# Two 16-head attentions rebuilt: 32-row score products, maximum folded into a transposed product, one unrolled pipeline

### Which function is being tuned?

```python
# cross-attention: x = x + xattn(layernorm(x), ctx, ctx); the maximum is taken before the mask
scores = jnp.einsum('bhqd,bhkd->bhqk', qp, kp)
scores = scores / math.sqrt(HD)
scores = scores * math.log(b)
scores = scores - jnp.max(scores, axis=-1, keepdims=True)
causal = jnp.triu(jnp.ones((t, t), bool), k=1)
scores = jnp.where(causal, -jnp.inf, scores)
num = jnp.exp(scores)
den = jnp.sum(num, axis=-1, keepdims=True) + 1.0
attn = num / den
out = jnp.einsum('bhqk,bhkd->bhqd', attn, vp)
...
# causal self-attention of the next stage, on nx = layernorm(layernorm(x))
qkv = nx @ Wqkv + bqkv
scores = jnp.einsum('bqhd,bkhd->bhqk', q, k) / jnp.sqrt(jnp.float32(HEAD_DIM))
scores = jnp.where(causal, scores, jnp.finfo(scores.dtype).min)
attn = jax.nn.softmax(scores, axis=-1)
out = jnp.einsum('bhqk,bhkd->bhqd', attn, v).reshape(B, S, D)
return out @ Wo + bo
```

### Which lines change?

Both attentions become one pipeline of 32 elements (16 cross, then 16 causal), written out without a hardware loop. Per element:

- The keys are spread by ScalarE instead of GpSimd, into `kmask` of 128 x (4 x 128): within each band of 32 rows (four heads) copy j keeps only the rows of the band's head j. The score product of four heads is then a product over the 32 rows of their band, two bands at a time in two PSUM banks.
- VectorE still takes the maxima (four reductions of 128 x 512). The maxima are transposed on TensorE (two transposes) and subtracted from the transposed queries in one 128 x 256 instruction; a row of `kmask` that is one carries the maximum into a second score product.
- That second product is made transposed (keys by queries), 16 products of 32 rows by 128 columns into banks that a bf16 product has filled with the mask. ScalarE takes the exponential straight from PSUM, and the result is what the product with the values needs. The 16 transposes, their four copies, the four subtractions and GpSimd's spreading and masking are gone.
- For the causal elements a bf16 product also puts the mask into the first scores, as before.
- The context is loaded by one transfer at the start, and GpSimd keeps only the layer norms' inverse roots.

```diff
-        X0, C0 = narrow(1, True), narrow(2, False)
-        NARROW = (-3, 3, 13, 16)
...
+BAND = P // G
...
+            sp.dma_start(ctx_all[:, :, :], a["ctx_1024"].rearrange("b r d -> r b d")).then_inc(L["ctx"], 16)
...
+            make(nc.gpsimd.memset(hidden_keys[:, :, :], 0.0))
+            make(nc.gpsimd.affine_select(out=hidden_keys[:, :, :], in_=hidden_keys[:, :, :], compare_op=ALU.is_ge, fill=NEG,
+                                         base=0, pattern=[[0, HG], [1, P]], channel_multiplier=-1))
...
+            make(nc.gpsimd.tensor_tensor(head_pair[:, :], head_of[:, 0:2 * HG], head_of[:, 2 * HG:4 * HG], ALU.add))
+            make(nc.gpsimd.tensor_tensor(head_in[:, :], head_pair[:, 0:HG], head_pair[:, HG:2 * HG], ALU.add))
+            make(nc.gpsimd.tensor_tensor(row_pair[:, :], ident[:, 0:2 * BAND], ident[:, 2 * BAND:4 * BAND], ALU.add))
+            make(nc.gpsimd.tensor_tensor(row_of[:, :], row_pair[:, 0:BAND], row_pair[:, BAND:2 * BAND], ALU.add))
...
+        values = [hb(f"values{p}", [P, H, BAND]) for p in range(3)]
+        kmask = [hb(f"kmask{p}", [P, HG, P]) for p in range(3)]
+        q_less = [hb(f"q_less{p}", [P, 2, P]) for p in range(2)]
+        peakw = [hb(f"peakw{p}", [P, 2 * P + BAND]) for p in range(2)]
...
+        NN = 2 * NB
+        SCORE_ORDER = (2, 3, 0, 1)
+        PEAK_ROW = (BAND // 2, BAND // 2 + 1, 0, 1)
...
+        def band(g):
+            return slice(BAND * g, BAND * g + BAND)
+        def peak_sides(p):
+            return peakw[p][:, 0:P], peakw[p][:, P + BAND // 2:2 * P + BAND // 2]
+        def pe_narrow(pe):
+            after_previous(pe, 1)
+            pe.wait_ge(L["ctx"], 16)
+            def scores(n, groups):
+                first = SCORE_ORDER.index(groups[0])
+                if n or first:
+                    pe.wait_ge(NS["peaks"], G * n + first)
+                if not cross(n):
+                    for g in groups:
+                        nc.tensor.matmul(bank[:, g % 2, :], ident16[:, :], future[:, :, :], start=True, stop=False)
+                if first == 0:
+                    pe.wait_ge(NS["q"], n + 1)
+                for g in groups:
+                    nc.tensor.matmul(bank[:, g % 2, :], qT[n % 2][band(g), :], kmask[n % 3][band(g), :, :],
+                                     start=cross(n), stop=True).then_inc(NS["score_ps"], 1)
+            def less_peak(n, groups):
+                if groups[0] == 0:
+                    pe.wait_ge(NS["less"], n + 1)
+                    if n:
+                        pe.wait_ge(NS["probs"], G * n)
+                else:
+                    pe.wait_ge(NS["probs"], G * n + 2)
+                for g in groups:
+                    nc.tensor.matmul(bank[:, 2 + g % 2, :], ident16[:, :], hidden_keys[:, :, :], start=True, stop=False)
+                for j in range(HG):
+                    for g in groups:
+                        mm = nc.tensor.matmul(quarters(2 + g % 2)[:, j, :], kmask[n % 3][band(g), j, :],
+                                              q_less[n % 2][band(g), j // 2, :], start=False, stop=j == HG - 1)
+                        if j == HG - 1:
+                            mm.then_inc(NS["less_ps"], 1)
+            for i in range(-3, NN + 2):
+                if element(i):
+                    pe.wait_ge(NS["peaks"], G * (i + 1))
+                    pe.wait_ge(NS["both"], min(i + 3, NN))
+                    for v, side in enumerate(peak_sides(i % 2)):
+                        mm = nc.tensor.transpose(quarters(4)[:, 2 + v, :], side, ident[:, :])
+                    mm.then_inc(NS["peakT_ps"], 1)
+                if element(i + 1):
+                    scores(i + 1, (2, 3))
+                if element(i):
+                    less_peak(i, (0, 1))
+                if element(i - 2):
+                    n = i - 2
+                    pe.wait_ge(NS["merged"], n + 1)
+                    nc.tensor.transpose(bank[:, 7, 0:P], merged[n % 2][:, :], ident[:, :]).then_inc(NS["mT_ps"], 1)
+                if element(i - 1):
+                    n = i - 1
+                    if n == 0:
+                        pe.wait_ge(NS["cleared"], 8)
+                    pe.wait_ge(NS["values"], n + 1)
+                    pe.wait_ge(NS["probs"], G * (n + 1))
+                    if n:
+                        pe.wait_ge(NS["headsT"], n)
+                    for h in range(H):
+                        mm = nc.tensor.matmul(quarters(6)[band(h % HG), h // HG, :], values[n % 3][:, h, :],
+                                              probs[n % 2][:, h, :], start=True, stop=True)
+                    mm.then_inc(NS["av_ps"], 1)
+                if element(i - 2):
+                    n = i - 2
+                    pe.wait_ge(NS["mT"], n + 1)
+                    if cross(n):
+                        mm = nc.tensor.matmul(bank[:, 7, 0:P], mergedT[n % 2][:, :], turned[:, X0_O, :], start=True, stop=True)
+                    else:
+                        nc.tensor.matmul(bank[:, 7, 0:P], mergedT[n % 2][:, :], c0_o[:, :], start=True, stop=False)
+                        mm = nc.tensor.matmul(bank[:, 7, 0:P], ones_row[:, :], c0_bo[0:1, :], start=False, stop=True)
+                    mm.then_inc(NS["out_ps"], 1)
+                if element(i + 2):
+                    n = i + 2
+                    pe.wait_ge(NS["both"], n + 1)
+                    if n:
+                        pe.wait_ge(NS["values"], n)
+                    own, other = bothT[n % 2][:, 0, :], bothT[n % 2][:, 1, :]
+                    if cross(n):
+                        nc.tensor.matmul(bank[:, 5, 0:P], turned[:, X0_K, :], other, start=True, stop=True)
+                        nc.tensor.matmul(bank[:, 5, P:2 * P], turned[:, X0_Q, :], own, start=True, stop=True)
+                        mm = nc.tensor.matmul(bank[:, 5, 2 * P:3 * P], other, turned[:, X0_V, :], start=True, stop=True)
...
+                    mm.then_inc(NS["qkv_ps"], 1)
+                if element(i + 1):
+                    scores(i + 1, (0, 1))
+                if element(i):
+                    less_peak(i, (2, 3))
+                if element(i + 3):
+                    n = i + 3
+                    pe.wait_ge(NS["normed"], n + 1)
+                    if n:
+                        pe.wait_ge(NS["both"], n)
+                    if cross(n):
+                        nc.tensor.transpose(quarters(4)[:, 1, :], ctx_all[:, n, :], ident[:, :])
+                    nc.tensor.transpose(quarters(4)[:, 0, :], normed[n % 2][:, :], ident[:, :]).then_inc(NS["both_ps"], 1)
+                if element(i - 1):
+                    n = i - 1
+                    pe.wait_ge(NS["headsT"], n + 1)
+                    if n:
+                        pe.wait_ge(NS["done"], n)
                     for g in range(G):
+                        mm = nc.tensor.transpose(quarters(7)[:, g, :], headsT[n % 2][:, g, :], ident[:, :])
+                    mm.then_inc(NS["back_ps"], 1)
+        def act_narrow(act):
+            after_previous(act, 1)
+            def exps(n, groups):
+                scale = LN_B * HD ** -0.5 if cross(n) else HD ** -0.5
+                for g in groups:
+                    act.wait_ge(NS["less_ps"], G * n + g + 1)
+                    if g == 0 and n >= 2:
+                        act.wait_ge(NS["av_ps"], n - 1)
+                    nc.scalar.activation(probs[n % 2][:, HG * g:HG * g + HG, :], quarters(2 + g % 2), ACT.Exp,
+                                         scale=scale).then_inc(NS["probs"], 1)
+            for i in range(-3, NN + 2):
+                if element(i):
+                    exps(i, (0, 1))
+                if element(i - 2):
+                    n = i - 2
+                    act.wait_ge(NS["mT_ps"], n + 1)
+                    if n >= 2:
+                        act.wait_ge(NS["out_ps"], n - 1)
+                    nc.scalar.activation(mergedT[n % 2][:, :], bank[:, 7, 0:P], ACT.Copy).then_inc(NS["mT"], 1)
+                if element(i - 1):
+                    n = i - 1
+                    act.wait_ge(NS["av_ps"], n + 1)
+                    if n >= 2:
+                        act.wait_ge(NS["back_ps"], n - 1)
+                    if cross(n):
+                        nc.scalar.activation(headsT[n % 2][:, :, :], quarters(6), ACT.Identity,
+                                             bias=row_of[:, HD:HD + 1]).then_inc(NS["headsT"], 1)
                     else:
+                        nc.scalar.activation(headsT[n % 2][:, :, :], quarters(6), ACT.Copy).then_inc(NS["headsT"], 1)
+                if element(i + 2):
+                    n = i + 2
+                    act.wait_ge(NS["qkv_ps"], n + 1)
+                    if n >= 3:
+                        act.wait_ge(NS["less_ps"], G * (n - 2))
+                    if n == NB:
+                        act.wait_ge(NS["bias"], 2)
+                    for j in range(HG):
+                        r = PEAK_ROW[j]
+                        bias = row_of[:, r:r + 1] if cross(n) else c0_bias_k[:, j:j + 1]
```

(194 more changed lines are left out.)

294 lines of the change are left out of this document (3 added, 291 removed).

### What did one profiled run look like?

The page is one execution under the profiler, slowest core; times in us unless marked ns, Lnnn a source line. Parts: engine busy times, 40 slices in busy tenths (PEclk is TensorE's granted clock), DMA queues, the critical chain, the costliest instruction groups (busy, mean ns, idle before and its releaser), DMA issues.

```text
span 1095.4 us, 21078 instructions
## 1 busy us (share of the span) xinstructions
PE 826.5 (75%) x6509; PEld 651.1 (59%) x6509; DVE 654.4 (60%) x1696; ACT 557.8 (51%) x1389; POOL 500.7 (46%) x659
## 2 busy tenths in 40 slices
PE   4664899985999999751997477899999995129960
PEld 3542555553556666631997255788888885029960
DVE  4863777773777777520564574767766775206645
ACT  2441666663556566350775243666666663116642
POOL 2373777773555453167454121333333332664533
PEclk9966999997999999655999598999999996559985
DMA  5004000000000000142312100000000004123122
GB/s 174 1 1 202 5 9 8 7 0 1 1 1 1 0 0 1 52 142 59 105 35 68 42 1 8 8 6 6 5 4 4 2 1 154 41 73 91 35 75 70
DMA packets 44160, 41.10 MB, mean 38 GB/s; under 512 B 4743, under 2 KB 39133, under 8 KB 43837
## 3 DMA queue, kind: packets, MB, share of 16 engines
q1 hardware_dynamic: 38684, 25.44, 7.9%
q0 software_dynamic: 4544, 9.38, 2.6%
q10 hardware_dynamic: 864, 5.45, 1.2%
HBM read 24.65 MB, written 15.61 MB: 37 GB/s over the span
## 4 chain that ended last, share of the span: by engine, by line
PE 57%; issue 11%; DVE 11%; POOL 9%; ACT 8%; DMA 3%; DVEq 0%; ACTq 0%; POOLq 0%; SPq 0%
PE bank L800 10%; PE bank L1713 6%; PE bank L1723 6%; POOL slots_in L1853 5%; PE bank L1367 5%; PE bank L825 4%; PE bank L856 3%; ACT probsT L901 3%; PE bank L1350 3%; PE bank L1384 3%; PE bank L1337 2%; PE bank L1324 2%; PE bank L880 2%; PE bank L803 1%; DVE probs L1513 1%
## 5 line engine op out<-in xcount | busy, mean ns | idle before, releaser
L993 POOL TENSOR_TENSOR wide<-kT,head_of 128x512 f32<-128x512 f32 x128 | 129.1, 1041 | 87.4 <-ACT kT L922 46.4
L1487 POOL TENSOR_TENSOR probs<-probs,den 128x512 f32<-128x512 f32 x64 | 65.8, 1042 | 147.6 <-DVE den L1524 147.6
L800 PE MATMUL bank<-wide,qT 128*128 128x512 f32 x256 | 128.8, 616 | 1.5 <-issue 1.3
L1866 POOL DMA_INDIRECT slots_out<-tile_y,tile_rows x78 | 78.1, 1001 | 81.7 <-DVE tile_y L2064 78.8
L1023 DVE TENSOR_REDUCE peak<-bank 128x4 f32<-128x512 f32 x128 | 87.3, 682 | 42.1 <-PE bank L800 25.5
L894 ACT ACTIVATE probs<-probs 128x512 f32<-128x512 f32 x128 | 77.2, 632 | 65.9 <-DVE probs L1027 65.2
L1823 ACT ACTIVATE hidden<-bank,w 128x128 f32<-128x128 f32 x312 | 89.0, 369 | 39.7 <-DVE w L2058 36.1
L2051 DVE COPY w<-experts 128x512 f32 x78 | 33.4, 428 | 116.2 <-PE bank L1713 76.2
L1027 DVE TENSOR_TENSOR probs<-bank,peak 128x512 f32<-128x512 f32 x128 | 88.4, 691 | 11.9
L1713 PE MATMUL bank<-tileT,w 128*128 128x128 f32 x624 | 86.2, 283 | 0.5 <-ACT tileT L1815 0.5
L1853 POOL DMA_INDIRECT slots_in<-m_rows,slot x64 | 62.0, 969 | 50.7 <-DVE slot L2013 31.8
(11 more groups left out here) (342 smaller groups left out, 1920.1 us busy)
## 6 DMA issues: line engine op xcount, KB each, us to landing
slots_in<-spare ACTq DMA_DIRECT2D x2, 2535.0 KB, 10.5
tile_rows<-slots_in SPq DMA_DIRECT2D x8, 520.0 KB, 3.9
w_rows<-in_L_ffn_fc_w SPq DMA_DIRECT2D x16, 256.0 KB, 3.6
pairs<-slots_out SPq DMA_DIRECT2D x16, 256.0 KB, 3.4
experts<-in_L_ffn_W SPq DMA_DIRECT2D x16, 256.0 KB, 5.2
ctx_rows<-in_ctx SPq DMA_DIRECT2D x32, 64.0 KB, 1.8
slots_out<-tile_y,tile_rows POOLq DMA_INDIRECT x78, 2.3
slots_in<-m_rows,slot POOLq DMA_INDIRECT x64, 2.3
```

Source lines behind the costliest of these rows:

```text
L800: mm = nc.tensor.matmul(bank[:, g, :], qT[p1][:, :], wide[p1][:, HG * g:HG * g + HG, :], start=True, stop=s.cross)
L993: nc.gpsimd.tensor_tensor(wide[p0][:, HG * g:HG * g + HG, :], kT[p0][:, :].unsqueeze(1).to_broadcast([P, HG, P]), head_of[:, HG * g:HG * g ...
L1866: nc.gpsimd.indirect_dma_start(slots_out[s.layer], bass.IndirectOffsetOnAxis(tile_rows[:, t, P:P + 1].bitcast(U32), 0), tile_y[t % SEND][: ...
```

### How fast was the old version?

| what | value |
|---|---|
| median of the runs | 1097.11 us |
| the profiled execution's own time | 1097.3 us |
| its span in the profile | 1095.4 us |
| TensorE busy over the span | 826.5 us (75%) |
| VectorE busy | 654.4 us (60%) |
| ScalarE busy | 557.8 us (51%) |
| GpSimd busy | 500.7 us (46%) |
| TensorE's share of the chain that ended last | 57% |

### Faster or slower?

New time over old: 1.0075, so slower.

The changed kernel takes 1107.33 us (median of nine runs, 1100.97 to 1109.72) against 1097.51 us before: the ratio is 1.0075 (95% interval 1.0051 to 1.0100), slower. The profiled execution took 1101.48 us, its span is 1099.7 us. The nine runs lie in two groups, three at 1101 to 1102 us (mean granted clock 0.882 to 0.883) and six at 1107 to 1110 us (0.870 to 0.881); the trace is of the first group, so what makes the 7 us between the groups stays open.

The account below looks back on a forecast made before the run. TensorE was taken to bound both attentions; 27 us less over 32 elements plus about 10 us at the join made 37 us, cut to 33 for new waits. From 1097.51 us this gave 1064 us, between 1035 and 1115 us.

Parts of the forecast that it names:

- TensorE's work per element falls from 9.0 to about 7.5 us: Cross element on TensorE: 16 transposes removed, 16 float32 products and four bf16 mask products added, 9.0 to about 7.5 us.
- two bands overlap: Score products on TensorE: products on different 32-row bands overlap, two bands at a time, 1.8 us for each score product.
- Causal elements: Causal attention's steady elements: about 10.9 us each before the change, estimated at 10.0 us after it.
- The wait for the copy of the next inputs: Start of each element: TensorE waits about 0.9 us for the last pair of exponentials and the copy of the next inputs.
- The join of the two pipelines: Where cross and causal attention meet: joining saves a drain and a fill, about 10 us.
- The sum: Whole kernel: 27 us less over 32 elements and about 10 us at the join, 37 us, cut to 33.
- held back for new waits: Whole kernel: the summed gain of 37 us was cut to 33 us for new waits.
- The other side: Score products: if 32-row products run one after another, about 2.7 us more per element, about 1174 us; slower 0.29.

### Why was the prediction wrong?

The prediction was 1064 us (1035 to 1115), faster with a chance of 0.67; the kernel became 0.75% slower, 1107.33 us. The time lies inside the range, but on the other side of the kernel before, and not by the mechanism that was forecast.

**The main cause.** The new score products use a band of 32 of the array's 128 rows each, and the time depends on how many of them run at once. TensorE's order puts the scores of two bands next to the second product of the other two, so that four bands could run together, but a full-array mask product stands between them. With the two mask products moved ahead of both, and nothing else changed, the kernel took 1036.26 us instead of 1107.33. With the bands then chosen so that the two neighbours use the same bands, it took 1085.36 us. So about 49 us went with the missing overlap, 43 of them in the steady elements. The other 22 us are mostly the extra changes between full-array and 32-row products: 0.6 us in each of 32 elements, or 19 us. The forecast had counted on two bands at a time, not on four: the 49 us are a gain that TensorE's order left out, and the miss itself lies in the step below. With the masks moved the same change is a gain of 5.7%.

**The step that failed: TensorE's work per element falls from 9.0 to about 7.5 us.** It rose. Without its waits a cross element took TensorE 8.7 us before (9.52 less 0.45 and 0.34 idle) and 9.1 us after (9.82 less 0.73). The forecast took off 2.2 us of transposes and put the new work together from 1.8 us for each of the two score products, 0.8 us for the masks and 0.25 us for the transposes of the maxima. (With the old scores at 3.6 us these terms give 7.85 us, not 7.5; 7.85 and the wait of 0.9 us make the 8.7 us that was forecast for the element.)

The idea behind it, that two bands overlap, held: two bands of scores took 1.06 us, against 1.72 us for two products of full height. The sizes did not. The trace shows 2.12 us for the first score product of an element, 2.18 us for the second, 1.08 us for the masks and 0.34 us for the transposes, 1.07 us more in all. Two smaller misses nearly cancel: the old transposes had taken 2.0 us by their steps and not 2.2, and the wait was 0.73 us and not 0.9. So the 1.07 us are nearly all of what lies between the forecast 8.7 us and the measured 9.82 us per cross element. I had priced the products as if each flowed into the next without a gap. With the masks ahead of them and both neighbours on the same bands, so that no mask stands between and four bands can't overlap, the same products took 0.96 and 0.98 us, still 0.28 us per element above the forecast.

The Trainium skill, "TensorEngine Tiling (Array Packing)", section "Key Properties", states that changing the tiling mode drains TensorE and that different tiles work in parallel. The traces are in line with both: the step of a pair of scores is 1.06 us before a full-array product and 0.96 us before another 32-row product, and four bands together took 1.1 us; the drain itself is not recorded.

**Causal elements.** Forecast were 10.0 us, 1.3 us above the cross element; measured were 11.87 us, 2.06 us above it. The 2.06 us are the two pairs of masks in the first scores, 0.53 us each, the two bias products, 0.41 and 0.42 us, and a wait at the start of 0.91 instead of 0.73 us. The forecast gave no terms for its 1.3 us. Before, the four masks stood between score products of full height and took 0.22 us each, 0.88 us per element, and the bias products 0.42 us each.

**The wait for the copy of the next inputs, about 0.9 us: right.** It was 0.73 us (cross) and 0.91 us (causal). With ScalarE's copy put ahead of the last two exponentials, and no other edit, the kernel took 1084.22 us, with a period 0.6 to 0.7 us shorter.

**The join of the two pipelines, 10 us: right in sign, but only part of what happens at the ends.** The join gained 20.1 us, and TensorE could start 7.0 us earlier, since it no longer waited 12 us for a small context load. Not foreseen was the fill: the new pipeline is one element deeper, and its first value product came 31.0 us after its first instruction instead of 19.6 us. The depth alone doesn't make that: with the masks ahead the same depth took 22.2 us (90.38 to 112.56). The changed kernel's TensorE ran at half clock through the whole fill, and the kernel with the masks ahead only until about 107 us. The three together gave 15.7 us.

**The sum.** Forecast for the elements were 27 us less; measured were 18 us more in the profiled execution. That difference of 45 us is more than the whole miss (37 us in the profiled execution, since the ends of the pipelines gave about 6 us more than forecast, 4 us had been held back for new waits, and 2 us were lost after the last value product). Most of it is the mis-sized work of TensorE: 1.1 us more than forecast for each cross and 1.87 us for each causal element in the steady stretches.

**The other side, 1174 us if 32-row products ran one after another:** this did not happen; two bands overlapped, 1.06 us against 1.72.

### What carries over to other kernels?

When products are cut to fewer rows so that they can share the array, price the sequence and not the product: look in TensorE's order for full-array instructions between them, and put neighbours on different rows. An instruction that looks cheap can cost more by what it separates than by its length: here a pair of mask products, 0.54 us long, cost another 0.9 us by where it stood (1.86 us per cross element, two pairs). Relieving engines that don't bound the stage, as here VectorE, ScalarE and GpSimd, did not shorten the element.

### What did the runs show of the hardware that was not expected?

Four 32-row bands in different PSUM banks took 1.1 us for work that I estimate at 3.44 us one after another (two score products at the 0.86 us of one before the change, and eight products of a quarter of that width at 0.215 us), 3.1 times faster. Where the second product started 0.24 us later, both took 1.34 us, 2.6 times faster. The Trainium skill, "TensorE: Matmul & The Clock Gate", section "Measured speedup vs the span model", gives 3.07 times for four row tiles; the 3.1 agree with it.

TensorE's granted clock came up at different times in the fill of the pipelines. The columns are as above, the granted clock is the third figure from the end. Three rows of the changed kernel come first, then one of the kernel with the masks ahead, then one of the kernel before:

```profile
100.00:110.00 10.00, 9.32 (x35) 4.70 (x36) 3.00 (x9) 3.27 (x9) 0.77 (x2) 0.50 0.00 0
110.00:120.00 10.00, 9.08 (x44) 4.78 (x42) 3.60 (x8) 1.36 (x3) 0.79 (x2) 0.50 0.01 2
120.00:130.00 10.00, 9.27 (x84) 5.80 (x84) 3.41 (x9) 4.97 (x12) 0.77 (x2) 0.85 0.00 0
```

```profile
110.00:120.00 10.00, 8.59 (x115) 6.54 (x115) 5.16 (x15) 5.17 (x15) 1.56 (x4) 1.00 0.01 2
```

```profile
110.00:120.00 10.00, 8.92 (x70) 5.62 (x70) 6.22 (x12) 5.84 (x13) 8.73 (x13) 1.00 0.02 7
```

The changed kernel ran at half clock (1.2 GHz) until about 123 us; TensorE was busy for 9.32 and 9.08 of 10 us before that. A pair of scores then took 2.0 us, and the elements that started at 100.68 and 114.44 us took 13.8 and 13.1 us instead of 9.81 us, 7.3 us more. The kernel before came to full clock (2.4 GHz) at about 105 us and the kernel with the masks ahead at about 107 us. The kernel with the masks ahead and the neighbours on the same bands stayed at half clock until about 122 us, like the changed kernel. Why the clock rose late in these two was not tried and stays open.
